# A GNN and mixture-of-experts kernel: the second sort spread over the three graph layers

## What was changed

The sort is cut by columns into three parts, with the first half in layer 0 and a quarter in each of layers 1 and 2. Each part keeps eight turns of six product blocks, so a turn holds 8, 4 and 4 halves instead of 16, and a gap about 6 and 12 products (of three matmuls) instead of 3. The heap is copied from PSUM to SBUF at the end of a part and put back by a matmul with the identity at the start of the next. The check of counts runs in layer 0 alone. `add_by_bf16_matrix` is gone: every layer now runs `split_parts`, `scatter_sorted`, `back_to_x`, `prepare_rows` and `add_neighbours` (the last two do nothing with this data), each a stage with a barrier at its end.

```diff
-        def scatter_sorted(q, place, gate, brought_back=False, beside=False):
+        def scatter_sorted(q, place, gate, brought_back=False, beside=None):
...
-            heap = psum[:, 0, 0:NB]
+            heap, heap_kept = psum[:, 0, 0:NB], small[:, 0, :]
...
-            FOLD = 4 if beside else 1
+            FOLD, from_col, to_col, checking = beside or (1, 0, C, False)
             HALVES = 4 * FOLD
-            TURNS = C // (SR * FOLD)
+            TURNS = (to_col - from_col) // (SR * FOLD)
...
-                        wait(act, checked, (K * BLOCKS + (i - 1)) * SHARES)
+                        if checking:
+                            wait(act, checked, (K * BLOCKS + (i - 1)) * SHARES)
...
-                        act.copy(stage[:, half, :], cols[:, bass.ds(k * SR + b * U, U), :])
+                        at = bass.ds(k * SR + (from_col + b * U), U)
+                        act.copy(stage[:, half, :], cols[:, at, :])
...
                         turns_ahead(act, TURNS, body)
+                        if beside:
+                            act.copy(heap_kept, heap)
...
-                        pe.matmul(heap, ident[:, :], starts[g][:, :], start=True, stop=True).then_inc(heap_set, 1)
+                        pe.matmul(heap, ident[:, :], heap_kept if from_col else starts[g][:, :], start=True, stop=True).then_inc(
+                            heap_set, 1)
...
-                                for p in shares_of(h):
+                                for p in shares_of(h) if checking else ():
                                     check(dve, K, p)
...
-        def add_by_bf16_matrix():
...
+        SORT_PARTS = ((2, 0, C2 // 2), (1, C2 // 2, C2 // 4 * 3), (1, C2 // 4 * 3, C2))
         for layer in range(3):
             load_layer(layer)
             project(f"_l{layer}", conv_out if layer else normed, D, scaled, weights=W_sb)
+            split_parts()
+            fold, from_col, to_col = SORT_PARTS[layer]
+            scatter_sorted(second, rank_place(), None, beside=(fold, from_col, to_col, layer == 0))
             if layer == 0:
-                split_parts()
-                scatter_sorted(second, rank_place(), None, beside=True)
                 choose_way()
-                back_to_x()
-                prepare_rows()
-                add_neighbours(0)
-            else:
-                add_neighbours(layer)
-                add_by_bf16_matrix()
+            back_to_x()
+            prepare_rows()
+            add_neighbours(layer)
```

More of the change, by code:

```diff
@@ L412, in scatter_sorted @@
             turned = psum[:, 5, :].bitcast(bf16).rearrange("p (u c) -> p u c", c=P)
-            FOLD = 4 if beside else 1
+            FOLD, from_col, to_col, checking = beside or (1, 0, C, False)
             HALVES = 4 * FOLD
-            TURNS = C // (SR * FOLD)
-            assert C % (SR * FOLD) == 0
+            TURNS = (to_col - from_col) // (SR * FOLD)
+            assert (to_col - from_col) % (SR * FOLD) == 0
             BLOCKS = NB // TURNS if beside else 0
@@ L513, in stage_half @@
                         half = slice(b * U, b * U + U)
-                        act.copy(stage[:, half, :], cols[:, bass.ds(k * SR + b * U, U), :])
-                        act.copy(stage_bf[:, half, 0:1], cols[:, bass.ds(k * SR + b * U, U), 2:3])
-                        act.mul(stage_bf[:, half, 1:2], cols[:, bass.ds(k * SR + b * U, U), 3:4], float(P)).then_inc(staged, 1)
+                        at = bass.ds(k * SR + (from_col + b * U), U)
+                        act.copy(stage[:, half, :], cols[:, at, :])
+                        act.copy(stage_bf[:, half, 0:1], cols[:, at, 2:3])
+                        act.mul(stage_bf[:, half, 1:2], cols[:, at, 3:4], float(P)).then_inc(staged, 1)
                     def program(act):
@@ L652, in body @@
                                     add_block(dve, K * BLOCKS + i, 6 + i % 2, cells_used, summed_up)
-                            if beside:
+                            if checking:
                                 dve.wait_ge(checked, (K + 1) * (BLOCKS * SHARES))
                                 rank_step.done(dve.tensor_tensor(largest[:, :], largest[:, :], worst, ALU.max), dve)
-                        turns_ahead(dve, TURNS, body, [rank_step], [3 * HALVES + (1 if beside else 0)])
-                        for p in range(SHARES if beside else 0):
+                        turns_ahead(dve, TURNS, body, [rank_step], [3 * HALVES + (1 if checking else 0)])
+                        for p in range(SHARES if checking else 0):
                             check(dve, TURNS, p)
```

## What the kernel has to compute

```python
# x: 6250 x 256; src, dst: 200000 edges, sorted by dst; edges = 131072 more, unsorted
x = x + gnn(layernorm(x), src, dst)              # three layers of this:
    h = x @ W;  out = segment_sum(h[src] * norm[:, None], dst) + b
x = x + ffn(layernorm(x), edge_index=[edges])    # attention over the second edge list (segment
                                                 # softmax by dst), top 2 of 4 experts per node
```

## Where the time went without the edit

| what | value |
|---|---|
| time, median of three runs | 7171.94 us |
| profiled execution, its own time | 7178.36 us |
| its span, first to last instruction | 7176.5 us |
| mean granted TensorE clock | 0.815 |
| PE, DVE, ACT, POOL busy over the span | 69%, 39%, 31%, 31% |
| sort and products of layer 0 | about 1780 to 3125 us |
| products of layer 1, of layer 2 | about 3245 to 4047 us, 4151 to 4953 us |

### One profiled run, no edit

One profiled execution on the slowest core, in us unless ns is written; L12 is line 12 of the kernel. 1 busy time (PEld: TensorE's weight loads), 2 busy tenths in 40 slices (PEclk: granted clock), 3 DMA queues, 4 the chain that ended last, 5 costly groups with the idle time before them and its releaser, 6 DMA issues. The chain is left out here.

```text
span 7176.5 us, 112229 instructions
## 1 busy us (share of the span) xinstructions
PE 4943.5 (69%) x39621; PEld 3950.5 (55%) x39622; DVE 2820.0 (39%) x6916; ACT 2222.3 (31%) x3203; POOL 2209.0 (31%) x2226
## 2 busy tenths in 40 slices
PE   3727777755999999968999889996399996000000
PEld 2614444445888888857888778885366563000000
DVE  4866666665988888841000110002300000001545
ACT  0216656514443444334333443332122221000000
POOL 0010000000777777730000000000177777775220
PEclk9995555556999999989999999998599998555555
DMA  0013333321222222223333233333422222110016
GB/s 13 14 41 166 161 161 161 163 75 65 65 61 60 63 59 64 59 62 86 102 101 101 79 93 99 98 99 98 144 41 50 43 47 29 8 8 15 24 61 215
DMA packets 301555, 566.48 MB, mean 79 GB/s; under 512 B 81158, under 2 KB 214350, under 8 KB 293855
## 3 DMA queue, kind: packets, MB, share of 16 engines
q1 hardware_dynamic: 230240, 548.07, 23.4%
q0 software_dynamic: 71040, 14.79, 3.0%
HBM read 317.38 MB, written 245.65 MB: 78 GB/s over the span
## 5 line engine op out<-in xcount | busy, mean ns | idle before, releaser
L1258 PE MATMUL psum<-arena 128*128 128x256 bf16 x21609 | 2508.3, 274 | 96.9 <-DVE arena L1392 82.0
L1258 PEld LDWEIGHTS psum<-arena 128*128 128x128 bf16 x21609 | 2073.1, 98 | 340.8 <-issue 70.8
L1728 POOL DMA_INDIRECT arena<-table,arena x1024 | 1019.7, 996 | 2377.2 <-DVEq L147 2050.3
L680 POOL DMA_INDIRECT sorted<-arena x1024 | 1017.9, 994 | 1668.8 <-POOLq L678 1357.1
L1274 ACT COPY arena<-arena 128x1568 bf16<-128x1568 bf16 x588 | 871.8, 1498 | 1015.7 <-PE psum L1258 697.8
L977 ACT CAST arena<-psum 128x1568 f32 x392 | 574.3, 1465 | 427.6 <-PE psum L963 427.6
L1265 DVE TENSOR_TENSOR arena<-arena,psum 128x256 f32 (+1 forms) x147 | 61.8, 421 | 1523.8 <-PE psum L1258 1523.8
L1838 DVE TENSOR_TENSOR_SCAN arena<-arena 128x1024 f32<-128x1024 f32 x32 | 70.9, 2284 | 1448.5 <-PEq L150 1447.6
L956 PE MATMUL psum<-arena 128*128 128x196 bf16 x3136 | 618.2, 354 | 0.7 <-DVE arena L930 0.7
L1862 PE MATMUL psum<-ident,arena 128*4 128x128 f32 (+1 forms) x6 | 2.2, 375 | 845.1 <-DVE arena L1845 499.2
L1862 PEld LDWEIGHTS psum<-ident,arena 128*4 128x4 f32 (+1 forms) x6 | 0.5, 82 | 845.9 <-DVE arena L1845 499.6
(11 more groups left out here) (279 smaller groups left out, 5021.0 us busy)
## 6 DMA issues: line engine op xcount, KB each, us to landing
arena<-adjacency SPq DMA_DIRECT2D x588, 392.0 KB, 3.2
adjacency<-arena SPq DMA_DIRECT2D x49, 3136.0 KB, 8.9
y_dram<-arena SPq DMA_DIRECT2D x196, 128.0 KB, 1.9
arena<-y_dram SPq DMA_DIRECT2D x28, 896.0 KB, 11.1
table<-arena SPq DMA_DIRECT2D x21, 896.0 KB
sorted<-arena POOLq DMA_INDIRECT x1024
arena<-table,arena POOLq DMA_INDIRECT x1024
arena<-in_x_dram SPq DMA_DIRECT2D x2, 6144.0 KB
```

The source lines that it names most:

```text
L680: pool.indirect_dma_start(out=rows[:, :], out_offset=bass.IndirectOffsetOnAxis(ap=row_u[:, r:r + 1], axis=0), in_=stage[:, r, :], in_offse ...
L1258: last = pe.matmul(to, cells_bf[:, s_ * NB + c, :], part[:, c, :], start=c == 0 and i == 0, stop=c == NB - 1 and i == 2)
L1728: pool.indirect_dma_start(out=edge[:, r, :], out_offset=None, in_=table2[:, :], in_offset=bass.IndirectOffsetOnAxis(ap=idx2_all[:, r:r + 1 ...
```

## Measured

Run time went up by 1.9%.

The kernel after the change takes 7309.68 us, the median of four runs (7307.23 to 7312.1), against 7171.91 us: a ratio of 1.0192, 95% interval 1.0176 to 1.0208. It is 138 us slower, where 77 us less was forecast. The profiled execution took 7308.06 us; its span is 7306.3 us, 129.8 us longer than that of the kernel before.

A forecast was written before the change was run, and what follows sets the result against it. GpSimd's stores were taken to pace layer 0 before, TensorE all three stages after (2892 to 2794 us). 7172 - 98 - 8 (GpSimd's run) + 28 (added starts and ends) = 7094; predicted 7095 us, range 7055 to 7145.

The forecast's parts named there:

- The stages' ends and starts: Around the products of layers 1 and 2: about 7 us more at each end and each start, 28 us together.
- GpSimd's run: GpSimd's work of about 8 us behind layer 0's last product, which was to go with the change.
- 3 x 783 + 445 us: All three layers after: TensorE's products at 783 us a layer plus 128 sort halves at 3.5 us, 2794 us.
- The strongest way to slower: TensorE waits for ScalarE's heap copy behind two pieces, 1.5 us each in 98 blocks: 290 us, about 7385; slower 0.06.
- the three stages before: Layers 0 to 2 before the change: 1326 us of GpSimd's stores plus 2 x 783 us of products, 2892 us.

## Afterwards

### Why the prediction was wrong

What bounds the kernel was read rightly. GpSimd paced the sort in layer 0 at 1.295 us for each indirect store, and with half of the stores there that stage fell from 1333.7 to 1035.0 us, where I had forecast 1006. The stages' ends and starts moved as reckoned, with other sizes: the next projection came 16 us sooner behind layer 0's last product, where I had 8 us for GpSimd's run; layer 1's end took 7 us more, as forecast; and the starts of layers 1 and 2 took some 20 us more each instead of 7, of which an estimated 18 had lain within the products before.

The step that failed is the sum "3 x 783 + 445 us" for what comes after: it takes a layer as its products (783 us alone) plus its share of the sort's own work on TensorE (445 us in all), as if nothing would wait in the new layers. They took 996.5 and 991.4 us instead of 894 us each. **The main cause is the order of ScalarE's work.** It spreads pieces of the matrix only behind its copies of the heap (the sort's table of next places), so what falls due in the last gap of a half (eight columns of the sort) and the first two of the next all waits for that next half's first copy. The widened gaps hold 12 products instead of 3, so those three gaps take 37 products, while the schedule has the last piece due only 18 products ahead of its use. At two of six block borders TensorE had to wait for two copies of 1.45 us, 3.1 us each time, with ScalarE idle for 2.96 us just before in the one shown. In layer 1 these waits were 50 of the 87 us that TensorE stood still, and behind nine of 16 it ran on at a lower granted clock (36 matmuls in 5.77 us or more instead of 4.10), by estimate another 16 us. With nothing changed but that order (the same copies, put ahead of the wait for the heap) the kernel took 7169.35 us, a ratio to the kernel before of 0.9987 instead of 1.0192: the whole loss is gone, 120 us of it as waits that the trace shows. Fetching the pieces further ahead, with the order left as it was, kept a ratio of 1.0170, so late transfers were not the cause.

The Trainium skill ("TensorE: Matmul & The Clock Gate", section "Architectural detail: the array is 16× 32×32, not 1× 128×128") has ScalarE and VectorE take their queues strictly first in, first out. The trace agrees: ScalarE stood for 2.96 us at the heap copy while two pieces that needed nothing from it lay behind.

Two smaller terms were put at nothing as well. VectorE added a finished block only behind its wait for the half's look-up, which cost TensorE 20 waits, 27.0 us; with the adds moved ahead of that wait, on top of the new order, the time fell by another 27 us to 7142.42. And layers 1 and 2 now run eight turns each of a loop that idles TensorE for about 2.5 us at six of them; with four turns each, at the same width of the gaps, the time fell by another 45 us to 7097.52, of which 19.5 us are the turns' own waits. The kernel before has six such waits, 14.6 us, in layer 0, where the same loop with as many products to a turn already ran, so this term could have been read beforehand.

With these three mended, layers 1 and 2 take 897.2 and 894.1 us against the 894 us forecast, and layer 0 takes 1018.9 us against 1006. So TensorE's work, 0.109 us a product matmul and 3.5 us for each eight columns of the sort, was sized about rightly; what the sum lacked was the waits and the lower clock behind them. That the ratio to the kernel before is then 0.9887, next to the forecast's 7095 / 7172 = 0.9893, is partly luck: the sum had put the three stages before at 2892 us, where they took 2934, and the stages' new starts and ends at 20 us, where most of 41 came.

The strongest way to slower that I named had the right engine and the two pieces between two copies of the heap, but the wrong place and price. I had TensorE wait for the copy of the heap behind those pieces, at every one of 98 blocks, 290 us. In the trace after the change no wait for the heap copy shows; the wait is at the head of a block, at one border in three. And a chance of 0.06 for slower was too low for a way that could be worked out from the gap widths and the schedule's 18 products in the code before.

### What to carry to other kernels

When work is put between the steps of a loop, count how many of its units pass while the engine that feeds it is bound to something else, and compare that with the lead its schedule has: a lead that was safe with 3 units in a gap failed with 12. On an engine that takes its work in order, place the copies that are already possible ahead of the next wait. A forecast that divides work between stages by TensorE's time needs a second look at every hand-over in the stage that gets denser, and at what each turn of its loop costs.

### What the runs showed of the hardware that I had not expected

A turn of TensorE's loop with 294 products (882 matmuls) in its body leaves it idle for 2.3 to 2.7 us, and at nine of the twelve such waits in layers 1 and 2 another 0.8 to 1.8 us a few matmuls later, though it waits for no other engine; the trace calls both "issue". A turn of 588 products cost no more, 2.3 to 2.4 us, and in the kernel before, where a turn of layer 1's loop has 98 products, the trace shows no such wait.

The granted clock falls behind short idle times, but not behind all. After the change it fell at nine of the 16 waits of 3.09 us in layer 1, while over the 10 us at the turns it stayed at 1.00 at five of six; with those waits gone it was 0.66 or 0.83 over the 10 us at each of the six turns. Why it fell at one and not at another was not tested. Over most of layer 1 it was 0.98 with the change, 0.99 with the waits for ScalarE and VectorE gone, and 1.00 with half the turns. The Trainium skill ("TensorE: Matmul & The Clock Gate", section "What's actually happening") puts it so that activity releases the throttle; the trace agrees, with 32 matmuls in 6.25 us right after idle times of 2.33 and 1.14 us at a turn, at a granted clock of 0.66 over 10 us, and 36 in 4.09 us soon after.
